# A hand-ordered two-layer decoder on one core: the same segments of every stage, issued in another sequence on each engine, with other PSUM banks for the tiles

## The chip, the cores and the metric

The kernel runs on one core of a Trainium2 chip. The metric is the device time of one execution in microseconds (us), as the median of several executions. Everything is one launch: all weights and inputs come from HBM, and the result goes back to HBM.

## What is computed

Eight sequences (batches, b = 0 to 7) of 256 rows by 256 columns in float32 go through two decoder layers of three blocks each. After each block the block's output is added to its input and the sum is layer-normalized. Cut to what matters:

```python
x = _layernorm(x + causal_conv(x, filt))              # layer 0 "attention": a long filter
x = _layernorm(x + cross_attention(x, ctx))           # 16 heads of 64, 116 text keys and 4 image keys, LoRA on q, k, v, o
x = _layernorm(x + mixture_of_experts(x))             # 8 experts, top 2, GELU
x = _layernorm(x + selective_scan(x))                 # state-space block: 512 channels, 16 states
x = _layernorm(x + cross_attention2(x, ctx))          # 16 heads of 16, 120 keys
x = _layernorm(x + attention(fff_q(x), fff_k(x), fff_v(x)))   # q, k, v from three tree-routed nets of 16 leaves
```

The selective scan is the one part with a recurrence over the 256 rows: `h = exp(dt*A)*h + dt*x*B`, `y = h*C`, for each of 16 states.

## The kernel before

**Stages.** The work is cut into stages, named by a letter. Z is the setup, done once: it adds the LoRA products to Wq, Wk, Wv and Wo, computes keys and values of both cross attentions for all batches, and stores them in HBM. Its 65 tiles on TensorE end with four key products of the second layer (`kk`, L1252) and eight value products (`vv0` to `vv7`, L1257), which VectorE takes out of PSUM with an addition (L932). Then there are, for each batch b: A (filter, first cross attention), B (experts), N (input projections, four-tap convolution, projection to dt, B and C), D (dt), S (the 16 scans), E (output projection of the scan block), X (second cross attention), F (tree nets and last attention). A1 is stage A of batch 1, and so on. A batch goes through A, B, N, D, S, E, X, F in this sequence; different batches overlap.

**Segments.** Every engine has for every stage a Python generator (`pe_A`, `dve_A`, `act_A`, `pool_A`, `sp_A` and so on) that issues a few instructions and yields; what lies between two yields is called a segment here. On TensorE (PE) stage A has 24 segments: `conv` (L1281 to L1283), `x1T` (four transposes, L1207), `q0` to `q3` (L1295), four of scores (L1314), `PT00` to `PT03` (transposed probabilities, L1333), `O00` and `O01` (L1350), `PT10` to `PT13`, the first half of `y1` (L1323), `O10`, `O11`, and the second half of `y1`. On VectorE (DVE) it has 14: `conv` (addition and statistics), `x1` (normalization, L888), eight of row maxima (L958 to L960), two of sums (L967 to L970), `y1` and `x2`. Stage F has 24 segments on PE: `x5T`, `node` (L1539), `selT` (L1547), then for each of three nets four hidden tiles (L1562 and L1564) and two halves of an output (L1575, L1577), then `S3`, `P3T`, `y4`. Between `node` and `selT` VectorE walks the tree (about ten small instructions, L1153 to L1165). N on PE is `xrT`, `u0`, `u1`, `skip0`, `skip1` (L1424) and `dbc` (L1434); on DVE two segments of convolution taps (L1049, L1054), and `bc3` (L1061 to L1067). D on PE is two tiles (L1443); ScalarE makes softplus of them, and VectorE `dtx` (L1073, L1075).

**The scan stage.** S has 16 segments on PE, each of two small products that broadcast B and C over the partitions (L1453, L1454). On VectorE it has 48 in series: an input product (`in`, L1091), the scan over 128 by 1024 elements (`scan`, L1099) and an output product (`out`, L1106) for each state. ScalarE makes exp(dt*A) ahead of each scan (L781), and GpSimd adds up the outputs (L583). The eight S stages follow one another: VectorE runs S1 after S0, because buffers and the order say so.

**What sets the sequence.** Each engine runs its instructions strictly in the order written out. Five strings, SP_ORDER, POOL_ORDER, ACT_ORDER, DVE_ORDER and PE_ORDER, list the segments: `S0:4` means the next four segments of S0. A segment that has to wait holds up all that stands behind it in its string. A sixth string, BANKS, gives the PSUM bank of each tile in the order of PE_ORDER; the semaphore counts of all waits follow from these strings.

```python
for _s, _b, _n in coming(PE_ORDER):
    for _name in FILLS[_s][_n]:
        _k = int(next(_bank))
        PLACE[_s, _b, _name] = (_k, _turns[_k])
        _turns[_k] += 1
...
def write_out(order, parts):
    for stage, b, _ in coming(order):
        next(parts[stage, b])
```

A tile waits until the tile before it in its bank has been emptied (`vacant`), and its reader waits until it is filled. Weights of the experts and of the tree nets go through two shared buffers, FW1 and FW2 (1 MB each), loaded by SyncE (SP) in `load_net` for each net in the order in which PE takes the nets. SP also stores the setup's products and loads the keys and values of each batch.

Of the kernel before, what the change touches and what calls it, by code (L numbers as in the profile page):

```python
# [67 lines left out]
def four(s):  # L68
# [27 lines left out]
    Z A0:7 A1:6 B0 Z D0 A1 S0:2 A2 S0 A2 S0:5 A2:2 B1 A2:2 S0:6 A2 A3:2 S0:6 A3:3 B2 A3 S0:6 A3 S0:4 A4 S0:2 D1 E0  # L96
    S1:2 X0 S1:4 A4 S1:12 X0 A4:3 B3 A4 S1:8 A4 S1:2 A5 S1:4 A5 D2 S2:2 E1 X1 S2:18 X1 A5:3 F0 A5 B4 S2:6 A5 S2:2 A6
    S2:4 A6 D3 S3:2 E2 X2 S3:20 X2 F1 A6:3 B5 A6 S3:10 D4 A6 E3 S4:2 X3 S4:2 A7 S4:8 A7 S4:10 X3 S4:2 F2 A7:3 B6 A7
    S4:8 D5 E4 A7 S5:2 X4 S5:18 F3 X4 S5:6 B7 S5:6 D6 E5 S6:2 X5 S6:16 F4 S6:2 X5 S6:12 D7 S7:2 E6 X6 S7:14 F5 S7:2 X6
    S7:14 E7 X7 F6 X7 F7  # L100
"""
ACT_ORDER = """
    Z:5 A0 Z:4 A0 Z A0:2 Z A0:2 Z A0:3 Z A0:3 Z A0:2 Z A0 Z:2 A0:4 Z:2 A0 Z A0:3 Z A0:2 Z A0:2 Z:10 B0 Z B0 A1:2 Z A1
    B0 Z A1:3 Z A1:2 Z A1:3 Z A1:2 Z A1:2 Z:4 A1:2 Z A1 N0 A1:2 N0:4 A1:3 D0:2 A1 D0 A1:2 S0 A1 S0:2 B1 S0 B1:2 S0
    A2:4 S0 A2:3 S0 A2:13 N1 A2 N1:2 S0 A2:4 N1:2 A2:2 D1:2 S0 D1 S0 B2:2 A3 S0 A3:3 B2 A3:3 S0 A3:8 S0 A3:10 S0 N2 A3
    S0 A3 S0 N2:2 S1 B3 S1 B3:2 S1 N2:2 S1 X0 D2:3 S1 X0 S1 X0:2 A4 X0:2 S1 X0:2 A4:2 S1 X0:2 A4 X0 A4 X0 S1 X0:2 S1
    A4:2 X0:4 S1 A4:5 X0 A4 S1 A4:2 F0 A4:8 F0:2 S1 A4:3 S1 N3 A4 F0 S1:2 F0:3 N3:2 S2 F0 S2 F0:3 B4 A5 S2:2 F0 X1 N3
    X1 S2 N3 B4 F0:2 D3:2 S2 D3 X1:2 F0:2 S2 A5:2 X1:2 S2 A5:2 X1:2 S2 X1:2 F0 X1:3 S2 X1 B4 X1 S2 X1 A5 X1:2 A5:4
# [1584 lines left out]
```

How the kernel before makes its waits and increments, by code:

```python
            def sp_Z():  # L422
                for n, name in enumerate(STAGED):
                    s = n % SLOTS
                    sp.wait_ge(*emptied("Z", 0, name))
                    if name[:2] == "vi":
                        f = int(name[2])
                        for b in range(NB):
                            src = Stage[IPA * b:IPA * (b + 1), s, :]
                            sp.dma_start(v0_all[b, TEXT:KEYS, f * 512:(f + 1) * 512], src).then_inc(slot_stored[s], 16)
                        sp.wait_ge(*emptied("Z", 0, V_FILLS[0][f]))
                        sp.dma_start(V[TEXT:KEYS, f * 512:(f + 1) * 512], Stage[0:IPA, s, :]).then_inc(vi0_stored, 16)
                    elif name[:2] == "kk":
                        m, f = int(name[2]), int(name[3])
# [6 lines left out]
                    else:  # L441
                        b, f = int(name[1]), int(name[2])
                        sp.dma_start(v0_all[b, 0:TEXT, f * 512:(f + 1) * 512], Stage[0:TEXT, s, :]).then_inc(slot_stored[s], 16)
                    yield name
                for b, name in enumerate(V2_FILLS):
                    sp.wait_ge(*emptied("Z", 0, name))
                    sp.dma_start(v2_all[b], V2s[b % 2].rearrange("j h d -> j (h d)")).then_inc(v2_stored[b % 2], 16)
                    yield name
# [19 lines left out]
            def load_net(n, w1_, w2_):  # L468
                if n:
                    sp.wait_ge(*filled(*layer1(NETS[n - 1])))
                sp.dma_start(FW1[:], w1_.rearrange("(k p) n -> p k n", p=P)).then_inc(fw1_loaded, 16)
```

## Time and profile before

| | us |
|---|---|
| median of 3 runs | 1503.95 |
| lowest and highest run | 1503.55, 1505.15 |
| the profiled execution, its own time | 1502.97 |
| its span, first to last instruction | 1501.0 |

The profile comes from one execution. Busy times are shares of its span; PE is TensorE's matmuls, DVE VectorE, ACT ScalarE, POOL GpSimd, SP SyncE. The granted clock is TensorE's: 1.00 means 2.4 GHz and 0.5 means 1.2 GHz. L numbers are lines of the kernel before; in the changed kernel the same code stands two lines higher, because two of the strings are a line shorter in all. Four marks are used to divide the time: the start of the first VectorE instruction of S0 (195.7 us, L1091), of S1 (377.0), of S2 (526.6) and of S6 (1111.1).

### The profile page before, as it was taken

The page shows a single profiled execution, that of the slowest core. Times are in us where ns is not written, and L with a number is a line of the kernel's source. Part 1 is how long each engine was busy: PE and PEld are TensorE (multiplying, and loading weights), DVE is VectorE, ACT ScalarE, POOL GpSimd, SP SyncE. Part 2 cuts the span into 40 slices and gives each one's busy share as a digit, 9 for nine tenths or more (in the row PEclk, how much of TensorE's full clock was granted, in tenths as well). Part 3 has the DMA queues.
Part 4 walks back from the last instruction along what each step waited for, and adds up shares of the span by engine and source line. Part 5 has one row for each costly group of instructions (what it writes and reads, how often), then busy time and mean ns, then how long its engine had stood idle before and what let it go on. Part 6 is the DMA issues. An engine that isn't in the chain of part 4 may idle for free.

```text
span 1501.0 us, 19741 instructions
## 1 busy us (share of the span) xinstructions
PE 1357.8 (90%) x7056; PEld 1014.0 (68%) x7056; DVE 1102.5 (73%) x1711; ACT 753.1 (50%) x1845; POOL 479.8 (32%) x370
## 2 busy tenths in 40 slices
...
PEclk6899987988886999999979999999899879889798
...
DMA packets 72137, 101.09 MB, mean 67 GB/s; under 512 B 16298, under 2 KB 58322, under 8 KB 72042
## 3 DMA queue, kind: packets, MB, share of 16 engines
...
## 4 chain that ended last, share of the span: by engine, by line
PE 73%; DVE 13%; issue 9%; ACT 2%; DMA 1%; SPq 0%; POOL 0%; DVEq 0%; POOLq 0%; ACTq 0%
PE ps L1562 11%; PE ps L1575 6%; PE ps L1406 4%; PE ps L1508 4%; PE ps L1295 4%; PE ps L1380 3%; PE ps L1577 3%; PE ps L1424 3%; PE ps L1564 3%; PE ps L1323 2%; PE ps L1314 2%; PE ps L1490 2%; PE ps L1267 2%; DVE hs L1099 2%; PE ps L1500 2%
## 5 line engine op out<-in xcount | busy, mean ns | idle before, releaser
L583 POOL TENSOR_TENSOR acc<-acc,hs 128x512 f32<-128x512 f32 x256 | 334.9, 1330 | 482.3 <-DVE hs L1099 478.0
L1099 DVE TENSOR_TENSOR_SCAN hs<-dA,hs 128x1024 f32<-128x1024 f32 x128 | 300.8, 2350 | 0.9 <-ACT dA L781 0.7
L781 ACT ACTIVATE dA<-dt,Aneg 128x255 f32<-128x255 f32 x512 | 217.3, 503 | 76.1 <-DVE hs L1099 72.5
L1562 PE MATMUL ps<-x5T,FW 128*128 128x256 f32 x768 | 218.4, 408 | 6.7 <-issue 5.7
L1091 DVE TENSOR_TENSOR hs<-dtx,ps 128x1024 f32<-128x1024 f32 x128 | 154.2, 1205 | 15.1 <-PE ps L1454 13.7
L1562 PEld LDWEIGHTS ps<-x5T,FW 128*128 128x128 f32 x768 | 133.6, 193 | 44.4 <-issue 17.6
L1106 DVE TENSOR_TENSOR hs<-hs,ps 128x1024 f32<-128x1024 f32 x128 | 155.8, 1217 | 2.7
L524 POOL TENSOR_TENSOR rstd<-var,half 128x2 f32<-128x2 f32 (+1 forms) x48 | 47.3, 985 | 308.1 <-DVE var L884 307.7
L837 ACT ACTIVATE hid<-ps,Cols 128x256 f32<-128x256 f32 x192 | 80.5, 478 | 120.3 <-PE ps L1564 119.9
L1575 PE MATMUL ps<-hid,FW 128*128 128x256 f32 x512 | 117.1, 382 | 4.3 <-issue 4.3
L1575 PEld LDWEIGHTS ps<-hid,FW 128*128 128x128 f32 x512 | 95.2, 190 | 19.6 <-issue 7.6
L615 ACT ACTIVATE PT<-ps 120x512 f32<-120x512 f32 x128 | 70.7, 602 | 57.9 <-PE ps L1333 36.7
L553 POOL TENSOR_TENSOR Pr<-Pr,rden 128x928 f32<-128x928 f32 x32 | 55.6, 1752 | 118.6 <-DVE Pr L970 118.6
L684 ACT ACTIVATE Pr<-ps,nmx 128x116 f32<-128x116 f32 x256 | 68.6, 381 | 27.0 <-DVE Pr L960 26.9
L808 ACT ACTIVATE Pr<-ps,nmx 128x120 f32<-128x120 f32 x256 | 67.8, 373 | 19.3 <-DVE nmx L1131 19.1
L958 DVE TENSOR_REDUCE nmx<-ps 128x4 f32<-128x464 f32 x64 | 40.6, 634 | 39.4 <-PE ps L1314 39.4
L1380 PE MATMUL ps<-x2T,FW 128*128 128x256 f32 x256 | 68.9, 422 | 0.0
L1508 PEld LDWEIGHTS ps<-V,PT 120*128 120x128 f32 x512 | 66.2, 210 | 2.6 <-issue 1.1
L1508 PE MATMUL ps<-V,PT 120*128 120x17 f32 x512 | 66.4, 275 | 0.6 <-ACT PT L615 0.3
L1295 PE MATMUL ps<-x1T,Wq 128*128 128x256 f32 x256 | 66.0, 408 | 0.8 <-ACT x1T L615 0.7
L1131 DVE TENSOR_REDUCE nmx<-ps 128x4 f32<-128x480 f32 x64 | 39.1, 651 | 37.5 <-PE ps L1490 37.3
L1207 PE MATMUL ps<-ident,R 128*128 128x128 f32 x128 | 24.3, 324 | 46.4 <-DVE R L888 45.7
...
## 6 DMA issues: line engine op xcount, KB each, us to landing
FW<-in_fw SPq DMA_DIRECT2D x48, 1024.0 KB, 5.4
FW<-in_w SPq DMA_DIRECT2D x16, 1024.0 KB, 5.8
...
```

Source lines behind the costliest of these rows:

```text
L583: nc.gpsimd.tensor_tensor(a2, a2, hs[:, (NS * b + n) % 3, 2 * h:2 * h + 2], ALU.add).then_inc(added, 1)
L615: return nc.scalar.activation(dst, src, ACT.Copy)
L781: last = nc.scalar.activation(dA[:, n % 2, m, 1:T], d[:, m, 1:T], ACT.Exp, scale=Aneg[:, m, n:n + 1])
L837: last = nc.scalar.activation(hid[:, m], bank("F", b, f"hid{j}{g}")[:, (m % 2) * T:(m % 2 + 1) * T], ACT.Relu, bias=col("f_b1", MF * j + m))
L1091: link(vec.tensor_tensor(hs[:, k % 3], dtx[:], bc(n)[:, 0:1, :].broadcast_to([P, NM, T]), ALU.mult))
L1099: vec.tensor_tensor_scan(h1, dA[:, n % 2].rearrange("p m t -> p (m t)"), h1, 0.0, ALU.mult, ALU.add)\
L1106: vec.tensor_tensor(h, h, bc(n)[:, 1:2, :].broadcast_to([P, NM, T]), ALU.mult)\
L1295: last = mm(bank("A", b, f"q{g}")[:, (m % 2) * T:(m % 2 + 1) * T], Wq[:, k, m * P:(m + 1) * P], x1T[:, k], start=k == 0, stop=k == 1)
L1380: last = mm(bank("B", b, f"h{g}")[:, (e % 2) * T:(e % 2 + 1) * T], FW1[:, k, e * EF:(e + 1) * EF], x2T[:, k], start=k == 0, stop=k == 1)
L1508: last = mm(bank("X", b, f"o{t}")[:, h * (DH1 + 1):(h + 1) * (DH1 + 1)], PT[:, h], V2[:, h], start=True, stop=True)
L1562: mm(h, FW1[:, k, m * P:(m + 1) * P], x5T[:, k], start=k == 0, stop=False)
L1575: mm(dst, FW2[:, m, o * P:(o + 1) * P], hid[:, m], start=m == 0, stop=False)
```

## The change

Only the six strings change. All generators, shapes, operations and buffers stay, and so does the number of instructions of every kind. As an example one line of each kind:

```diff
 PE_ORDER = """
-    A0 Z:15 A0 Z:7 A0 Z:2 A0:2 Z A0:2 Z A0 Z A0 Z:2 A0 Z:5 A0:4 Z A0:4 Z A0:5 Z A0 Z:8 A1 Z B0 Z B0:2 A1 B0 A1 Z A1 B0
+    Z:15 A0 Z:8 A0 Z A0:2 Z A0:2 Z A0 Z A0 Z A0:2 Z:5 A0:2 Z:2 A0:11 Z A0 Z:4 B0 Z B0:6 Z B0:4 Z:2 B0:2 Z:3 N0 Z N0:4
...
 SP_ORDER = """
-    L:2 B0:2 Z:11 A1 Z:4 A1 Z:12 B1 Z:3 A2 Z:4 B1 Z:4 A2 Z:7 X0:2 B2:2 A3:2 B3 A4 B3 A4 F0 X1 F0 X1 A5:2 F0:4 B4:2
+    L B0:2 L Z:12 A1 Z:2 A1 Z:6 B1 Z:3 B1 Z:22 X0:2 A2:2 B2 A3 B2 A3 B3 A4 B3 A4 F0 X1 F0 X1 F0 A5 F0:3 A5 B4:2 X2:2
...
 BANKS = """
-    0123456701234567 0123456701234567 0123456710234567 0213402135607213 4605213746052137 4605234601753426
+    0123456701234567 0123456701234567 0123456701346701 2531246701254670 1234675012346750 1234675012346750
```

What moves, counted in segments between the marks (the first instruction of S0, S1, S2 and S6 on the engine named):

- Ahead of S0 PE ran 22 of A1's 24 segments, 59 of the 65 setup tiles and A0, B0, N0 and D0. Now it runs one segment of A1 (`conv`) and all 65 setup tiles there. A1's other 21 come after S0 has begun, and so do ten of A1's segments on VectorE (maxima and sums); four of the setup's additions on VectorE, which came after, now come ahead.
- From S0 to S2 VectorE gains those ten and loses the four, and it loses A4's last two segments (`y1`, `x2`) and A5's first two (`conv`, `x1`). All else there is the same. PE gains A1's 21 and four hidden tiles of F0 there, and loses the setup's last six tiles, A4's last eleven segments and A5's `conv`.
- From S2 to S6 PE gains A4's last eleven segments, A5's `conv` and one segment of F4 (half of an output), and loses four hidden tiles of F0 and one tile of N7 (`u1`). VectorE gains the four segments of A4 and A5 that it lost before S2, and nothing else.
- From S6 on the segments on both engines are the same but for one tile of N7 and one half output of F4, in slightly other sequence.
- On SP the load of B0's expert weights (2 MB) comes ahead of the group of weights that has the scan block's.

**First place: PE around the end of N0 and the start of S0.** L1350 and L1333, L1323 are A1's, L1257 the setup's `vv` products, L1443 is D0, L1453 and L1454 S0. Before:

```order
L1424 MATMUL ps<-xrT,Win 128x256 x8
L1424 MATMUL ps<-xrT,Wsk 128x256 x8
L1350 MATMUL ps<-PT,V 64x128 x8
L1333 MATMUL ps<-ident,Pr 120x128 x8
L1434 MATMUL ps<-xs,Wdbc 96x256 x4
L1333 MATMUL ps<-ident,Pr 120x128 x4
L1257 MATMUL ps<-R 120x256 x2
L1443 MATMUL ps<-low 128x256 x4
L1333 MATMUL ps<-ident,Pr 120x128 x4
L1323 MATMUL ps<-Wo,qT 128x256 x8
L1350 MATMUL ps<-PT,V 64x128 x8
```

With the change (L1250 is `kk`, L1255 `vv`, L1279 to L1281 A1's `conv`, L1432 N0's `dbc`, L1441 D0, L1451 and L1452 S0):

```order
L1422 MATMUL ps<-xrT,Wsk 128x256 x8
L1265 MATMUL ps<-Wv,R 120x512 x10
L1250 MATMUL ps<-R 128x480 x8
L1255 MATMUL ps<-R 120x256 x16
L1279 MATMUL ps<-R,Toep 128x256
L1280 MATMUL ps<-R,Toep 128x256
L1281 MATMUL ps<-R,Toep 128x256
L1432 MATMUL ps<-xs,Wdbc 96x256 x4
L1441 MATMUL ps<-low 128x256 x4
L1451 MATMUL ps<-bc_0,Sel 128x256
L1452 MATMUL ps<-bc_0,Sel 128x256
```

All `vv` products now stand between `skip1` and `dbc` of N0, and A1's score, probability and output segments stand behind S0's first three.

**Second place: VectorE there.** L888 is `x3`, L932 the addition that empties a `vv` tile, L1049 and L1054 the taps of N0, L1061 to L1067 `bc3`, L1073 the first of D0. Before:

```order
L888 TENSOR_SCALAR R<-R,mv,rstd 128x256 x2
L932 TENSOR_TENSOR x4T<-ps,Rows 120x16x16
L1049 TENSOR_SCALAR xs<-Uin,Cols 128x256 x2
L1054 SCALAR_TENSOR_TENSOR xs<-Uin,Cols,xs 128x256 x6
L1049 TENSOR_SCALAR xs<-Uin,Cols 128x256 x2
L1054 SCALAR_TENSOR_TENSOR xs<-Uin,Cols,xs 128x256 x6
L1061 TENSOR_TENSOR mb<-ps,bc_0 32x256
L1065 CAST bc_0<-mb 32x256
L1067 TENSOR_TENSOR bc_0<-mb,bc_0 32x256
L932 TENSOR_TENSOR x5T<-ps,Rows 120x16x16
L1073 SCALAR_TENSOR_TENSOR dt<-dt,Uin 128x1024
```

With the change (two lines higher; L939 and the three after it are A1's `conv`):

```order
L886 TENSOR_SCALAR R<-R,mv,rstd 128x256 x2
L930 TENSOR_TENSOR x4T<-ps,Rows 120x16x16
L930 TENSOR_TENSOR x5T<-ps,Rows 120x16x16
L1047 TENSOR_SCALAR xs<-Uin,Cols 128x256 x2
L1052 SCALAR_TENSOR_TENSOR xs<-Uin,Cols,xs 128x256 x6
L1047 TENSOR_SCALAR xs<-Uin,Cols 128x256 x2
L1052 SCALAR_TENSOR_TENSOR xs<-Uin,Cols,xs 128x256 x6
L939 TENSOR_TENSOR R<-ps,R 128x512
L874 BN_STATS bn<-R 128x6 x2
L878 BN_AGGR mv<-bn 128x2 x2
L882 TENSOR_SCALAR var<-mv 128x2
L930 TENSOR_TENSOR x4T<-ps,Rows 120x16x16
L1059 TENSOR_TENSOR mb<-ps,bc_0 32x256
```

Two `vv` additions now stand ahead of N0's taps, where one stood, and A1's `conv` stands between the taps and `bc3`.

**Third place: PE between `node` and `selT` of F2.** L1539 is `node`, L1547 `selT`. Before (L1406 and L1407 are B5, L1333 and L1350 A6):

```order
L1539 MATMUL ps<-Nw,x5T 128x45 x4
L1406 MATMUL ps<-FW,hid 128x256 x8
L1407 MATMUL ps<-B,mb 128x256
L1406 MATMUL ps<-FW,hid 128x256 x8
L1407 MATMUL ps<-B,mb 128x256
L1333 MATMUL ps<-ident,Pr 120x128 x16
L1350 MATMUL ps<-PT,V 64x128 x16
L1333 MATMUL ps<-ident,Pr 120x128 x8
L1547 MATMUL ps<-ident,lv 48x128 x2
```

With the change (L1537 is `node`, L1545 `selT`; between them a tile of A6's queries, one of its scores, and half of D4's L1441):

```order
L1537 MATMUL ps<-Nw,x5T 128x45 x4
L1293 MATMUL ps<-x1T,Wq 128x256 x4
L1312 MATMUL ps<-Kc,qT 128x120 x8
L1441 MATMUL ps<-low 128x256 x2
L1545 MATMUL ps<-ident,lv 48x128 x2
```

Far less work stands between the two segments. F0, F1 and F3 change in the same way.

## Rows read from the trace of the kernel before

**Rows 1.** Page: busy time of each engine; granted TensorE clock in 40 slices
```profile
PE 1357.8 (90%) x7056; PEld 1014.0 (68%) x7056; DVE 1102.5 (73%) x1711; ACT 753.1 (50%) x1845; POOL 479.8 (32%) x370
...
PEclk6899987988886999999979999999899879889798
```

**Rows 2.** Windows between the marks; first line names the columns
```profile
core 0: us, PE busy (x) PEld busy (x) DVE busy (x) ACT busy (x) POOL busy (x), PEclk, DMA share, GB/s
0.00:193.00 193.00, 182.04 (x843) 119.89 (x844) 67.24 (x174) 78.03 (x191) 23.17 (x25) 0.90 0.47 131
195.70:377.00 181.30, 143.69 (x818) 117.36 (x815) 158.56 (x267) 92.11 (x217) 64.70 (x48) 0.85 0.17 52
377.00:526.60 149.60, 125.23 (x664) 96.78 (x662) 134.29 (x201) 82.30 (x200) 57.37 (x44) 0.82 0.12 37
526.60:1111.10 584.50, 562.46 (x3101) 433.42 (x3101) 517.59 (x785) 342.58 (x839) 227.93 (x172) 0.96 0.20 63
1111.10:1501.00 389.90, 341.72 (x1620) 244.37 (x1618) 222.21 (x286) 155.74 (x396) 106.59 (x83) 0.90 0.19 61
```

**Rows 3.** Timeline of DVE, 175 to 197 us: start, duration, line, operation
```profile
176.06 0.74 DVE L1049 TENSOR_SCALAR xs<-Uin,Cols 128x256 f32<-128x256 f32 x2 [1.90 <-ACT Uin L615]
...
180.23 2.71 DVE L1054 SCALAR_TENSOR_TENSOR xs<-Uin,Cols,xs 128x256 f32<-128x256 f32 x6
...
186.67 0.42 DVE L932 TENSOR_TENSOR x5T<-ps,Rows 120x256 f32<-120x256 f32 x1
...
195.70 1.21 DVE L1091 TENSOR_TENSOR hs<-dtx,ps 128x1024 f32<-128x1024 f32 x1
```

**Rows 4.** Groups by line, PE matmuls: busy us, mean ns, idle before
```profile
L1562 PE MATMUL ps<-x5T,FW 128*128 128x256 f32 x768 | 218.4, 408 | 6.7 <-issue 5.7 <-DVE nsel L1171 1.0
...
L1575 PE MATMUL ps<-hid,FW 128*128 128x256 f32 x512 | 117.1, 382 | 4.3 <-issue 4.3
...
L1295 PE MATMUL ps<-x1T,Wq 128*128 128x256 f32 x256 | 66.0, 408 | 0.8 <-ACT x1T L615 0.7
...
L1323 PE MATMUL ps<-Wo,qT 128*128 128x256 f32 x256 | 58.1, 380 | 0.5 <-ACT qT L615 0.5
...
L1314 PE MATMUL ps<-Kc,qT 64*128 64x120 f32 x512 | 40.4, 306 | 3.3 <-DVE hid L1027 2.5 <-ACT x5T L615 0.8
...
L1333 PE MATMUL ps<-ident,Pr 128*120 128x128 f32 x256 | 37.2, 297 | 9.3 <-POOL Pr L553 9.3
...
L1350 PE MATMUL ps<-PT,V 120*64 120x128 f32 x512 | 34.8, 285 | 0.0
...
L1424 PE MATMUL ps<-xrT,Wsk 128*128 128x256 f32 x128 | 28.9, 379 | 0.0
...
L1207 PE MATMUL ps<-ident,R 128*128 128x128 f32 x128 | 24.3, 324 | 46.4 <-DVE R L888 45.7 <-DVE R L1182 0.7
...
L1281 PE MATMUL ps<-R,Toep 128*128 128x256 f32 x16 | 5.6, 432 | 4.7 <-DMA ident<-in_ident_in 4.7
...
L1257 PE MATMUL ps<-R 96*120 96x256 f32 x32 | 7.9, 385 | 0.0
```

**Rows 5.** Windows in which DVE works on segments of A0 alone
```profile
68.70:87.20 18.50, 18.50 (x84) 9.37 (x85) 13.02 (x32) 11.98 (x46) 3.44 (x3) 1.00 0.30 81
106.20:110.00 3.80, 3.80 (x15) 2.33 (x14) 2.59 (x8) 1.24 (x5) 0.71 (x1) 1.00 0.19 53
```

**Rows 6.** Timeline of PE at three waits, with the releaser
```profile
371.11 1.12 PE L1207 MATMUL ps<-ident,R 128*128 128x128 f32 x4 [9.35 <-DVE R L888]
...
475.00 1.12 PE L1207 MATMUL ps<-ident,R 128*128 128x128 f32 x4 [7.83 <-DVE R L888]
...
1210.13 0.59 PE L1547 MATMUL ps<-ident,lv 128*48 128x128 f32 x2 [3.25 <-issue]
```

**Rows 7.** Page, DMA issues; and timeline of DVE near 60 us
```profile
FW<-in_w SPq DMA_DIRECT2D x16, 1024.0 KB, 5.8
...
59.79 0.87 DVE L923 TENSOR_SCALAR Win<-Win,Cols 128x512 f32<-128x512 f32 x2
```

More of the change, by code:

```diff
@@ L95 @@
 POOL_ORDER = """
[L96 to L100, printed above, removed]
+    Z A0:7 B0 Z D0 A1:2 S0:2 A1:4 S0:6 A1 A2:2 S0:6 A2:2 B1 A2:2 S0:6 A2 A3:2 S0:6 A3:4 B2 S0:4 A3 S0:2 D1 A4 E0 X0
@@ L104 @@
[L104 to L108, printed above, removed]
@@ new lines @@
+    B1 A2 B1:4 A2:4 S0 A2:3 B1 A2 B1 S0:3 N1 S0:2 N1 S0:2 N1 S0:2 A2 S0 A2 A3 S0 A3 B2 S0 B2 S0:6 A3:2 B2 S0 A3:2 B2:4
+    A3:5 S0 A3 B2:2 S0:3 D1 S0 A3 S0 A3 S1 A4 E0 S1:2 B3 S1 E0 N2 E0 N2 B3 S1:2 X0:2 S1 B3 S1 X0:2 B3:3 S1 B3 X0:2
+    S1:2 A4 X0:2 S1:3 B3 N2 S1 X0 S1 B3 S1:2 X0 S1:4 X0 S1:3 A4:2 X0 S1 A4:2 F0 S1 A4 F0 A4 S1:8 A4:3 S1 A4 S1:10 D2
+    S1:2 S2 E1 S2:3 N3:2 E1 S2 N3 S2:2 E1 S2:3 A4 S2:2 X1:2 S2 A4 A5 S2 X1 B4 X1 S2 B4 A5 S2:3 X1 B4 X1 S2 B4:4 F0
+    X1:2 S2:5 B4 S2 B4 X1 S2 F0 S2 F0 X1 S2:3 X1 S2 X1 S2:3 F1 A5:2 S2 F1 S2:9 A5:2 S2:3 D3 S2 S3 E2 A5:2 N4 E2 N4 E2
```

108 lines of the change are left out of this document (55 added, 53 removed).

## The prediction, made before the changed kernel had run

> **What bounds the kernel now.** I read the page's first two parts, then windows between the scan stages, then the chain and the waits. TensorE is busy 90% of the span, VectorE 73%, GpSimd 32% [rows 1], so TensorE looks like the bound. The windows say that this holds only in part [rows 2]. Up to S0 TensorE is busy 182.0 of 193 us and VectorE 67. From S0 to S2 (195.7 to 526.6, 330.9 us) VectorE is busy 158.6 + 134.3 = 292.9 us and idle 38.0, while TensorE's 268.9 busy us fall at a mean clock of 0.85 and 0.82, so that stage ends by VectorE. From S2 to S6 (584.5 us) TensorE is busy 562.5, idle only 22.0, and VectorE 517.6: TensorE ends it. After S6 both thin out, and nothing but a tile or two differs there, so I cost the time from S6 on at nothing. The cover is that F5 to F7, X5 to X7 and S6 and S7 stand in nearly the old sequence; without it the waits between `x5T` and `selT` of the last batches would show.
>
> No operation is added or removed. The question is what each stage must hold, and what waits the new rows make. The marks are counted on VectorE; the profiled execution took 1502.97 us, 1.0 under the median of 1503.95.
>
> **Ahead of S0: -9.7.** On TensorE 21 segments of A1 leave this part: `x1T` 4 matmul records of 0.19 us, queries 32 of 0.26, scores 64 of 0.079, eight transposed tiles of 4 records of 0.145, three `O` tiles of 16 of 0.068, half of `y1` 16 of 0.227, busy time by count [rows 4]. That is 0.8 + 8.3 + 5.0 + 4.6 + 3.3 + 3.6 = 25.6 us. Six `vv` tiles come in, each 4 records of 0.247: 5.9. So S0's first tile could stand 19.7 us earlier, at 193.0 - 19.7 = 173.3; these means hold half-clock stretches too, so the gain may be 17, and 176 is the other end. But the chain through VectorE does not move that far. The taps of N0 now wait behind two `vv` additions, and the second `vv` tile is followed on TensorE by six more (5.9), by `conv` (6 records of 0.35, 2.1), `dbc` and D0 (8 records each, taken at the 0.226 of N's other tiles [rows 4], 1.8 each). So it ends 11.6 us before S0's first tile, between 161 and 164. Two additions of 0.42 us bring 162 to 165; the taps took from 176.06 to 182.94, 6.9 us [rows 3], so they end between 169 and 172, and S0's first VectorE instruction came 12.8 us after them [rows 3]. A1's `conv` and statistics, about 2 us, now stand in between. That makes 184 to 187; I take 186 instead of 195.7. The later `vv` additions before D0 each wait for a store by SP; their cover is the 12.8 us between the taps and S0, which ScalarE and TensorE set.
>
> **S0 to S2 on VectorE: +6.1.** It gains ten segments of A1 and loses four `vv` additions, `y1` and `x2` of A4, `conv` and `x1` of A5. Ten such segments of A0 were 13.0 us of busy time and `y1` with `x2` 2.6 [rows 5]; `conv` with `x1` are the same operations, 2.6; four `vv` additions of 0.42 [rows 3] are 1.7. 13.0 - 1.7 - 2.6 - 2.6 = +6.1. With the 38.0 us of idle time as they were, the stage takes 337.0. TensorE has to do more there as well: +25.6 of A1, -5.9, minus A4's last eleven segments (five transposed tiles 2.9, four `O` 4.4, `y1` 7.3: 14.5) and A5's `conv` 2.1, and four hidden tiles of F0 more (8 records of 0.284 and some 0.6 of small ones: 2.9 each, 11.5). That is +14.6, 283.5 in 337: 84% where it was 81%. Its cover is VectorE's load, and the first rival is what happens if that cover is too thin.
>
> **S2 to S6 on TensorE: +7.4.** It gains those eleven segments, 14.5, `conv` 2.1, half an output of F4 (16 records of 0.229 and 0.7 for the rest, 4.4), and loses 11.5 of F0 and `u1` of N7 (8 of 0.226, 1.8). 14.5 + 2.1 + 4.4 - 11.5 - 1.8 = 7.7 by means that hold half-clock records; at 0.96 of the clock I take 7.4. VectorE gains 5.2, with 66.9 us idle to hide them. Bounds: nothing if the 22.0 us of TensorE's idle time take it up, 7.7 + 22 if VectorE adds waits of its own as often as TensorE has now. The row of busy time is nearest, since 96% leaves little room.
>
> **New short covers: +2.** With the tree's `selT` right behind `node`, TensorE waited 3.25 us even where VectorE was free to walk the tree [rows 6]. Before, F0 to F3 had a whole group of segments in between; now there is one score tile (1.3 us) in F0, about 3 in F1, 4.3 in F2 and 4 in F3. Against 3.25 that leaves 2 us in F0 (in the part that VectorE ends), nothing to 1 in the others, and one scan of 2.3 us in VectorE's way adds up to that much each time: 0 to 9 us together, 2 taken, as most of the time VectorE is due at the tree's place. The other sign exists too: B3's `x2T` waited 9.35 us and F0's `x5T` 7.83 [rows 6], and both now have 5 to 8 us of other segments in front. Both lie in the part that VectorE ends, so I count them at nothing.
>
> A step past a queue: SP now issues B0's two expert loads (1 MB each, 5.8 us to landing) ahead of the group with the scan's weights, which VectorE first needs at 59.8 us [rows 7]. Some 6 to 12 us of the DMA's start-up traffic are passed; the additions there come no earlier than before, because TensorE's 15 setup tiles are first. I take nothing; if they were late, A0's maxima behind them would be, up to 5 us.
>
> **Sum.** -9.7 + 6.1 + 7.4 + 2.0 = +5.8. 1502.97 + 5.8 = 1508.8 us, 0.3% over the median. A difference of 0.2% (3 us) is about what a measurement of this kernel can tell from none.
>
> The page Perfetto Trace Analysis of the Trainium skill (Optimization Strategy) says that where the busiest engine changes over time, interleaving those regimes can improve performance. The new order takes setup products out of S0's stage, so by that rule the time should come out worse than by counting alone; the first rival is this case.
>
> **Rival 1, TensorE becomes the bound before S2.** After S0 has begun, A1 runs on TensorE almost alone: `x1T`, queries, scores, maxima, exponentials, sums and GpSimd's normalization one after another, with only single tiles of S0 between. While it waits its clock drops: from S0 to S2 the mean was 0.83 where it idled, against 0.96 in the full stage [rows 2]. If TensorE's added 14.6 us and the 4 us behind the new `selT` waits do not fit beside VectorE, the stage costs +18.6 instead of +6.1: 1508.8 + 12.5 = 1521.3. It decides from the point where TensorE is busy over about 95% of a stage. For it: TensorE is at 84% there by busy time already and rises. Against it: 84% is not 95%.
> The page TensorE: Matmul & The Clock Gate of the Trainium skill (Why this matters for your kernels) asks for no idle gaps between matmul bursts, for the clock falls back; the trace agrees, 0.82 and 0.96 being the means of the stages with and without them.
>
> **Rival 2, faster: fewer waits on the path.** If B3's and F0's waits, 17.1 us together, were on the path after all (TensorE late, VectorE then idle: it was idle 38.0 us in that part), their new covers take them away: -9.7 + 6.1 - 17.1 + 7.4 = -13.3, that is 1489.7. For it: VectorE's waits there end by TensorE. Against it: VectorE was busy 89% of the part, and the new `selT` and A1 waits come in their stead.
>
> **Rival 3, nothing to see.** The same total work, the same scans in series, the same end: the start's 9.7 us are given back by S2 and S6 (+6.1 and half of 7.4), and 1502.97 + 0.1 = 1503.1 remains. For it: both orders fill both engines. This is also the case that the change does little.
>
> **Chances.** The forecast 0.35 (own range 1504 to 1514), rival 1 0.20 (1514 to 1530), rival 2 0.33 (1485 to 1500), rival 3 0.12 (1500 to 1507). Slower by over 0.2% (above 1507): most of the forecast and rival 1, 0.49. Within 0.2%: 0.17. Faster: 0.34. Cases of both signs hold the chance, so the range takes nearly all: 1487 to 1528.
>
> **What would show it.** The first VectorE instruction of S0 near 186, that of S2 near 523, that of S6 near 1117, and 390 us from there. TensorE's idle time before L1545 above 15.4 in all. Wrong if S0 starts after 190, if S0 to S2 takes under 325 or over 345, or if S2 to S6 takes under 585. If that part is short with TensorE's idle time well under 22, rival 2's kind of gain was there; if VectorE's idle time from S0 to S2 rises above 45 while TensorE's busy time passes 285 at a lower clock, it was rival 1.

## The result: 1467.6 us, a ratio of 0.976, against a forecast of 1508.8

The changed kernel took 1467.57 us (median of 4 runs, 1465.93 to 1470.56), the kernel before 1503.75 beside it (1500.89 to 1505.15): ratio 0.9764, interval 0.9741 to 0.9787, 36 us faster. That lies outside the range on record.

The page of the changed kernel, its busy line, the granted clock and the chain that ended last:

```profile
PE 1350.9 (92%) x7056; PEld 1007.3 (69%) x7056; DVE 1095.6 (75%) x1711; ACT 752.8 (51%) x1845; POOL 480.8 (33%) x370
...
PEclk9999979988977999999999999999999799789799
...
PE 60%; DVE 24%; issue 11%; DMA 2%; POOL 2%; ACT 1%; SPq 0%; DVEq 0%; POOLq 0%; ACTq 0%
```

The chain of the kernel before reads:

```profile
PE 73%; DVE 13%; issue 9%; ACT 2%; DMA 1%; SPq 0%; POOL 0%; DVEq 0%; POOLq 0%; ACTq 0%
```

The path that ended last lies less on TensorE than before (60% against 73%) and more on VectorE (24% against 13%).

Windows of the changed kernel between the same marks (the columns are those of [rows 2]):

```profile
0.00:190.40 190.40, 173.04 (x685) 112.00 (x686) 59.14 (x150) 64.22 (x147) 16.28 (x21) 0.95 0.47 133
190.40:375.00 184.60, 153.34 (x978) 125.54 (x976) 168.72 (x288) 107.45 (x266) 67.78 (x53) 0.89 0.17 50
375.00:515.60 140.60, 125.82 (x652) 94.94 (x653) 126.53 (x192) 80.93 (x201) 57.44 (x41) 0.87 0.13 43
515.60:1088.70 573.10, 562.82 (x3176) 433.49 (x3175) 518.62 (x801) 345.48 (x843) 235.88 (x175) 0.98 0.21 66
1088.70:1468.60 379.90, 335.90 (x1570) 241.31 (x1568) 222.60 (x286) 154.69 (x393) 103.46 (x83) 0.89 0.19 60
```

Against [rows 2] the start is 5.3 us shorter, S0 to S2 5.7 (330.9 to 325.2), S2 to S6 11.4, the rest 10.0: 32.4 in all, the difference of the two spans. TensorE's own account gives the same 32.4 us: its busy time fell by 6.9 (1357.8 to 1350.9) and its idle time by 25.5 (143.2 to 117.7). VectorE's idle time fell by 25.5 as well. None of this is less work, for both kernels have 7056 matmul records. From S0 to S2 TensorE even issued 1630 of them (978 + 652) where it had 1482 (818 + 664), and from S2 to S6 3176 against 3101, both in less time.

These windows come from one execution each. The traces of the runs below hold the same sequences again, and show how far a window repeats. The table has the range in us, and in brackets the number of traces. A kernel that leaves work out counts only in stretches that keep all of theirs. A kernel that mixes the two orders counts only in stretches that are wholly of one order, follow a stretch of the same order, and hold the same TensorE records as in that order.

| stretch | old order | new order |
|---|---|---|
| ahead of S0 | 193.7 to 198.4 (9) | 189.1 to 191.7 (5) |
| S0 to S2 | 330.8 to 330.9 (3); with other banks 335.4 to 336.4 (3) | 325.2 (1); with other banks 326.8 and 327.0 (2) |
| S2 to S6 | 582.3 to 589.0 (6) | 573.1 to 577.9 (5) |
| S6 to the end | 384.8 to 396.6 (7) | 371.8 to 379.9 (5) |

No range touches its neighbour, so all four stretches did get shorter; by how many us each is known only to within the width of its ranges.

The part after S0 had to be longer by my working and is shorter. Where did the waits go? Groups by line in the changed kernel (line, form, count, busy us, mean ns, then the idle time before them and its releaser):

```profile
L1205 PE MATMUL ps<-ident,R 128*128 128x128 f32 x128 | 23.0, 309 | 18.3 <-DVE R L886 18.1 <-DVE hs L1104 0.2
...
L1545 PE MATMUL ps<-ident,lv 128*48 128x128 f32 x16 | 4.0, 341 | 11.0 <-issue 10.8
...
L1089 DVE TENSOR_TENSOR hs<-dtx,ps 128x1024 f32<-128x1024 f32 x128 | 153.7, 1201 | 3.0 <-PE ps L1452 1.6 <-POOL acc L581 1.2
...
L1114 DVE SCALAR_TENSOR_TENSOR R<-R,ps 128x512 f32<-128x512 f32 x8 | 5.4, 678 | 5.8 <-PE ps L1461 5.8
```

and the last two in the kernel before:

```profile
L1091 DVE TENSOR_TENSOR hs<-dtx,ps 128x1024 f32<-128x1024 f32 x128 | 154.2, 1205 | 15.1 <-PE ps L1454 13.7 <-POOL acc L583 1.2
...
L1116 DVE SCALAR_TENSOR_TENSOR R<-R,ps 128x512 f32<-128x512 f32 x8 | 5.5, 683 | 23.3 <-PE ps L1463 23.3
```

TensorE's wait for normalized rows fell from 46.4 us [rows 4] to 18.3. VectorE's wait for the scan's broadcasts fell from 15.1 to 3.0, and that for the scan's output projection (`my`, segment E) from 23.3 to 5.8. The broadcasts' wait is the one that repeats badly: six other traces of the old order have 17.4 to 26.0, while four of the new one have 3.0 to 3.3. Some waits of VectorE rose, that for the expert stage's output from 7.9 to 10.7 and that for `y1` from 20.9 to 22.7. On the whole they fell on both sides, TensorE's for VectorE and VectorE's for TensorE. That leaves several stories, and most of the experiments went to telling them apart.

### The profile page after: what moved, and what is told of

Its sections match the earlier page's. It is cut to its first block, busy times and chain, and to the rows that moved or that the text cites. A ratio compares the mean times of both kernels' runs of the same rounds, so it can differ in the third digit from the quotient of the medians.

```text
span 1468.6 us, 19739 instructions
## 1 busy us (share of the span) xinstructions
PE 1350.9 (92%) x7056; PEld 1007.3 (69%) x7056; DVE 1095.6 (75%) x1711; ACT 752.8 (51%) x1845; POOL 480.8 (33%) x370
## 4 chain that ended last, share of the span: by engine, by line
PE 60%; DVE 24%; issue 11%; DMA 2%; POOL 2%; ACT 1%; SPq 0%; DVEq 0%; POOLq 0%; ACTq 0%
PE ps L1560 8%; PE ps L1573 5%; DVE hs L1097 5%; PE ps L1506 4%; DVE hs L1089 3%; PE ps L1321 3%; PE ps L1404 3%; PE ps L1575 3%; DVE hs L1104 2%; PE ps L1378 2%; PE ps L1293 2%; DVE xs L1052 2%; PE ps L1498 2%; PE ps L1265 2%; PE ps L1488 2%
## 5 line engine op out<-in xcount | busy, mean ns | idle before, releaser
L581 POOL TENSOR_TENSOR acc<-acc,hs 128x512 f32<-128x512 f32 x256 | 324.4, 1289 | 479.0 <-DVE hs L1097 474.7
L1560 PE MATMUL ps<-x5T,FW 128*128 128x256 f32 x768 | 224.9, 417 | 7.4 <-DVE nsel L1169 5.2
L1560 PEld LDWEIGHTS ps<-x5T,FW 128*128 128x128 f32 x768 | 137.6, 199 | 46.1 <-issue 17.6
L551 POOL TENSOR_TENSOR Pr<-Pr,rden 128x928 f32<-128x928 f32 x32 | 60.9, 1925 | 56.8 <-DVE Pr L968 56.8
L1562 PEld LDWEIGHTS ps<-nsel,Sel 48*64 48x64 bf16 x384 | 20.4, 103 | 67.1 <-issue 67.1
L1293 PE MATMUL ps<-x1T,Wq 128*128 128x256 f32 x256 | 62.6, 395 | 2.5 <-ACT x1T L613 2.4
L1378 PE MATMUL ps<-x2T,FW 128*128 128x256 f32 x256 | 64.1, 404 | 0.0
L1173 DVE TENSOR_REDUCE mx<-ps 128x2 f32<-128x512 f32 x8 | 5.5, 683 | 77.4 <-PE ps L1587 77.4
```

The lines of the kernel that those rows point to most:

```text
L581: nc.gpsimd.tensor_tensor(a2, a2, hs[:, (NS * b + n) % 3, 2 * h:2 * h + 2], ALU.add).then_inc(added, 1)
L1293: last = mm(bank("A", b, f"q{g}")[:, (m % 2) * T:(m % 2 + 1) * T], Wq[:, k, m * P:(m + 1) * P], x1T[:, k], start=k == 0, stop=k == 1)
L1378: last = mm(bank("B", b, f"h{g}")[:, (e % 2) * T:(e % 2 + 1) * T], FW1[:, k, e * EF:(e + 1) * EF], x2T[:, k], start=k == 0, stop=k == 1)
L1560: mm(h, FW1[:, k, m * P:(m + 1) * P], x5T[:, k], start=k == 0, stop=False)
```

## Experiments

### Banks alone, order alone

My rule gives each tile, in TensorE's order, the bank whose last reader ended first in the trace. `b_banks` is the kernel before with banks by that rule, `a_banks` the changed orders with banks by it.

The first line of BANKS, for `b_banks` against before and for `a_banks` against the changed kernel (the ones after it differ likewise):

```diff
-    0123456701234567 0123456701234567 0123456710234567 0213402135607213 4605213746052137 4605234601753426
+    0123456701234567 0123456701234567 0123456710234567 0213402135607213 4605213476052134 7605237601345726
...
-    0123456701234567 0123456701234567 0123456701346701 2531246701254670 1234675012346750 1234675012346750
+    0123456701234567 0123456701234567 0123456701346701 2531246701254670 1234670512346701 2536470125364701
```

> The five orders of the kernel before, word for word, with PSUM banks given by another rule: each tile of PE's order takes the bank that was emptied first in the trace of before. Three theories of the 36 us. Waits: the new order covers TensorE's waits with other segments; banks alone do nothing, 1500 to 1508 us. Banks: the new bank string lets tiles go on earlier; then this one should gain as well, at least 10 us, under 1494. Start: what matters is the order ahead of S0; 1500 to 1508 here.

> The changed kernel's orders with banks given by the same rule from its own trace. Waits and start: 1465 to 1471 us, as with the banks of the change. Banks: the change's own banks were part of the gain, over 1475.

`b_banks` took 1506.1 us, ratio 1.0017 [0.9999, 1.0036]; `a_banks` 1471.4, 0.9796 [0.9776, 0.9817]. The banks by this rule change the old order's time by less than the measurement can tell (the interval holds 1), and the changed order keeps its gain with them; so the order gives the gain. Within the kernel they are not neutral: from S0 to S2 the old order took 335.4 us with them, where it has 330.9 in [rows 2]. All hybrids and moves below have banks by this rule, so `b_banks`, and not the kernel before, is the kernel that differs from them in the order alone.

### Which stretch of the order

In the hybrids one order is used up to a mark, and from there the other, on all five engines, each segment once. `b0_a` begins as before and changes at S0; `a0_b` is the reverse; 2 and 6 stand for the marks of S2 and S6. The seam of `b0_a` in GpSimd's table:

```diff
-    Z A0:7 A1:6 B0 Z D0 A1 S0:2 A2 S0 A2 S0:5 A2:2 B1 A2:2 S0:6 A2 A3:2 S0:6 A3:3 B2 A3 S0:6 A3 S0:4 A4 S0:2 D1 E0
+    Z A0:7 A1:6 B0 Z D0 S0:8 A1 A2:2 S0:6 A2:2 B1 A2:2 S0:6 A2 A3:2 S0:6 A3:4 B2 S0:4 A3 S0:2 D1 A4 E0 X0 S1:8 B3 A4
```

> The order of before for all segments that had ended at S0's start (195.7 us), the changed order for all that is left. Waits: the gain lies after S0 (the profile of the change puts 5.3 us ahead of S0's start, 5.7 between S0 and S2, 11.4 between S2 and S6, 10.0 after), so 1470 to 1480. Start: the gain is lost, 1495 to 1508.

> The other way round: the changed order up to S0's start (190.4 us), then that of before. A1's 21 segments on TensorE then come after S0's start, in the old sequence. Waits: 1495 to 1510, with A1's waits and without the new covers. Start: 1468 to 1485.

> The order of before up to S2's start (526.6 us), the changed order for what is left. By the profile's parts 21.4 of the 32.4 us lie after S2: if they come from the sequence after S2 alone, 1476 to 1486. If they are paid for ahead of S2 (work put forward so that the later stages have less to do), 1495 or more.

> The changed order up to S2's start (515.6 us), then that of before. Sequence after S2 alone: 11 us of gain at most, 1488 to 1496. Work put forward: under 1485.

> The order of before up to S6's start (1111.1 us), then the changed one. S6 to the end took 389.9 us before and 379.9 in the change, though both hold nearly the same segments. If that is the sequence there, 1491 to 1497; if it is how much was done ahead of the mark, 1500 to 1506.

> The changed order up to S6's start (1088.7 us), then that of before. Sequence: 1475 to 1480. What was done ahead of the mark: 1466 to 1471.

| switch at | before, then changed | changed, then before |
|---|---|---|
| S0 | 1468.9, 0.9776 [0.9758, 0.9794] | 1535.9, 1.0229 [1.0203, 1.0254] |
| S2 | 1489.4, 0.9884 [0.9834, 0.9934] | 1509.4, 1.0045 [1.0030, 1.0060] |
| S6 | 1500.3, 0.9985 [0.9958, 1.0012] | 1483.4, 0.9864 [0.9821, 0.9907] |

First column: the order from S0 on holds the whole gain (`b0_a` is level with the changed kernel), and the new start is worth nothing. Its 5.3 us are work of A1 moved past the mark. From S2 on the order is worth 10 to 25 us by the interval, from S6 on nothing that can be told from zero (the interval holds 1). Against `b_banks`, 1506.1 us, the three are 37, 17 and 6 us, the last with overlapping intervals.

The second column does not add up to that. With the new order up to S0 the kernel is slower than with none of it, and with the new order up to S2 it has given back everything (1509.4, which is not clear of `b_banks`). The old order expects A1 done before S0; behind the new start, A1's remaining segments come first, and S0 begins at 212.9 us instead of 195.7. All three of this column were slower than either of their two theories allowed, and `b2_a` fell between its two. A stretch of an order is only good behind the stretch it was made for, so these kernels locate the gain but don't split it into terms. After S6 the new order alone brings nothing, but going back to the old one there costs 12 to 16 us (`a6_b` against `a_banks` and the changed kernel). The window from S6 to the end in `a6_b`:

```profile
1093.70:1482.50 388.80, 336.55 (x1570) 242.74 (x1569) 221.98 (x286) 154.60 (x393) 106.50 (x83) 0.89 0.18 59
```

and in `b0_a`, whose orders are the new ones from S0 on:

```profile
1085.80:1461.10 375.30, 331.04 (x1570) 237.13 (x1568) 222.72 (x286) 154.41 (x393) 103.14 (x83) 0.90 0.19 61
```

Both have 1570 matmul records left at S6, the kernel before 1620 [rows 2]. TensorE's lead of 50 records was worth something only to a tail that was ordered for it: with the lead and the new tail this stretch took 371.8 to 379.9 us in five traces, with the lead and the old tail 388.8, which lies among the old order's 384.8 to 396.6.

### Giving the named waits back one by one

Two theories so far: E, VectorE stands before short tiles that TensorE has queued too late (23.3 and 15.1 us); N, TensorE stands before rows that VectorE has not normalized. Each can be tried by moving a few segments in TensorE's table only. `b_my`, for one batch, and `b_cov`'s two places:

```diff
 PE_ORDER, b_my: E1, one of the moves by 1 to 3 segments for E1 to E7
-    A4 X0 A4 X0 S1 X0 F0:2 A4:2 S1 A4:6 F0:2 A4:3 S1 A4:2 N3 F0 S1 N3:2 A4 S1 F0:2 S1 A5 F0:2 S2 F0:2 S2 F0:2 B4 A5 F0
-    S2 E1 N3:2 F0 X1 F0 S2 X1 F0 N3 B4 S2 F0 D3:2 X1 A5 F0 A5 S2 A5:2 X1 S2 F0 X1 S2 F0 X1 B4 S2 B4 X1:3 B4 S2 X1:2 B4
+    A4 X0 A4 X0 S1 X0 F0:2 A4:2 S1 A4:6 F0:2 A4:3 S1 A4:2 N3 F0 S1 N3:2 A4 S1 F0:2 S1 A5 F0:2 S2 F0:2 S2 F0:2 B4 E1 A5
+    F0 S2 N3:2 F0 X1 F0 S2 X1 F0 N3 B4 S2 F0 D3:2 X1 A5 F0 A5 S2 A5:2 X1 S2 F0 X1 S2 F0 X1 B4 S2 B4 X1:3 B4 S2 X1:2 B4
...
 PE_ORDER, b_cov
-    S0 B2 A3 B2 A3:2 B2 A3 S0 B2 A3 S0 B2 A3 B2:4 A3:2 B2 A3 B2 A3:5 S0 A3:6 N2 S0 A3 N2:2 A3 S0 A3 S0 A4 S1 B3:3 S1
+    S0 B2 A3 B2 A3:2 B2 A3 S0 B2 A3 S0 B2 A3 B2:4 A3:2 B2 A3 B2 A3:5 S0 A3:6 N2 S0 A3:2 S0 A3 S0 N2:2 A4 S1 B3:3 S1
...
-    A4 X0 A4 X0 S1 X0 F0:2 A4:2 S1 A4:6 F0:2 A4:3 S1 A4:2 N3 F0 S1 N3:2 A4 S1 F0:2 S1 A5 F0:2 S2 F0:2 S2 F0:2 B4 A5 F0
+    A4 X0 A4 X0 S1 X0 A4:4 F0:2 S1 A4:4 F0:2 A4:3 S1 A4:2 N3 F0 S1 N3:2 A4 S1 F0:2 S1 A5 F0:2 S2 F0:2 S2 F0:2 B4 A5 F0
```

> The kernel before, with one thing changed: on TensorE the output projection tile of the scan (L1463), for which VectorE waits after each scan group, stands one to three segments earlier for batches 1 to 7 (before, TensorE reached it 2.5 to 7.5 us after VectorE had its input ready). Theory E (the gain is VectorE's time standing before that tile's reader): VectorE waits there 24.6 us in all before, at least 4.1 + 3.2 + 7 of them in the stretch from S6 on that VectorE fills; so 7 to 15 us faster, 1489 to 1497, and S6 to the end 380 to 384 instead of 389.9. Theory N (what counts is TensorE's own waits for normalized rows, which this leaves alone): within 3 us of the kernel before.

> As b_my, and besides it the nine pairs of scan broadcast matmuls (L1453, L1454) for which VectorE stood 1.2 to 2.3 us each stand up to three segments earlier on TensorE. Theory E+S (TensorE delivers short tiles too late for a VectorE that has nothing else): 3 to 10 us faster than b_my alone, in all 10 to 22 us faster than the kernel before. Theory N: within 3 us of the kernel before. If b_mybc equals b_my, the broadcast waits were 1 to 2 us each that VectorE would have stood through anyway.

> The kernel before, with cover for two of TensorE's waits and nothing else: the two N2 tiles (L1424) that stood between A3's outputs now stand ahead of B3's x2T, and four of A4's transposed tiles (L1333) that stood behind F0's node now stand ahead of F0's x5T. Before, TensorE waited 9.35 and 7.83 us there. Cover is 3.6 and 2.4 us. Theory N (those waits are on the path): 4 to 6 us faster, 1498 to 1500, and TensorE's waits at the two places shorter by about the cover. Theory E+S: within 2 us of the kernel before, since VectorE ends the part from S0 to S2.

> b_mybc and b_cov together: a few TensorE segments in other places, everything else as before. If the three kinds of waits are the whole gain, about 25 us faster than the kernel before and within 8 of the changed kernel (1467 to 1480). If the gain comes from the sequence as a whole (TensorE's work spread otherwise over the stages), these few moves give under half of it: over 1485.

All four are slower than the kernel before: `b_my` 1529.4, 1.0176 [1.0155, 1.0197]; `b_mybc` 1519.0, 1.0105 [1.0084, 1.0126]; `b_cov` 1511.6, 1.0045 [1.0029, 1.0061]; `b_all` 1524.7, 1.0138 [1.0114, 1.0162]. Both theories miss, in sign. Part of it is the banks: against `b_banks` the four are 23, 13, 5.5 and 19 us slower. The groups of `b_my`:

```profile
L1116 DVE SCALAR_TENSOR_TENSOR R<-R,ps 128x512 f32<-128x512 f32 x8 | 5.4, 677 | 5.8 <-PE ps L1463 5.8
...
L1091 DVE TENSOR_TENSOR hs<-dtx,ps 128x1024 f32<-128x1024 f32 x128 | 154.3, 1205 | 30.0 <-PE ps L1454 28.7 <-POOL acc L583 1.2
...
L1463 PE MATMUL ps<-Wout,gate 128*128 128x256 f32 x128 | 31.3, 399 | 9.5 <-DVE gate L1113 9.5
```

and two of them in `b_banks`, which has the order unmoved:

```profile
L1091 DVE TENSOR_TENSOR hs<-dtx,ps 128x1024 f32<-128x1024 f32 x128 | 154.3, 1206 | 26.0 <-PE ps L1454 24.7 <-POOL acc L583 1.2
...
L1463 PE MATMUL ps<-Wout,gate 128*128 128x256 f32 x128 | 29.6, 384 | 0.0
```

The aimed wait is exactly as short as in the changed kernel, 5.8 us, but TensorE now waits 9.5 us for VectorE's gate, where it had waited for none. The broadcasts' wait is 30.0 us; at most some 4 us of that are the move's doing, since `b_banks` has 26.0 without it. From S6 on the kernel takes 15.4 us more than in [rows 2], most of it as TensorE's busy time (351.0 against 341.7) at a clock of 0.88:

```profile
1122.20:1527.50 405.30, 350.97 (x1620) 251.79 (x1618) 222.80 (x286) 155.97 (x396) 106.41 (x83) 0.88 0.18 59
```

`b_mybc` shortens the broadcasts' wait too, to 12.4 us, and is still 15 us slower than before. `b_cov`, the smallest of the four, is 8 us slower than before, but only 5.5 slower than `b_banks`, with intervals that overlap. It shows the same on TensorE's side; its timeline of PE at the two places:

```profile
372.37 1.12 PE L1207 MATMUL ps<-ident,R 128*128 128x128 f32 x4 [5.12 <-DVE R L888]
...
476.35 3.71 PE L1333 MATMUL ps<-ident,Pr 128*120 128x128 f32 x16 [7.68 <-POOL Pr L553]
```

B3's wait fell from 9.35 [rows 6] to 5.12 and F0's from 7.83 to nothing, but the four tiles put ahead of F0 waited 7.68 themselves for GpSimd's normalized rows. The aimed waits fell and others came up: in the moves tried here, moving a segment moved the wait. Of the 17.2 us of waits at the two places `b_cov` left 12.8, so theory N was tried in part. Single moves with every other table as it was don't show what the new sequence does as a whole.

### Taking work off one engine

So I asked directly what the two parts are bound by, with kernels that leave work out. In `cut_pe_early` the queries of A2 and A3 and the first expert layers of B1 to B3 are summed over half their depth; in `cut_dve_early` the product with C covers half of the channels in S0 and S1. `cut_pe_mid` halves the depth of the first layer in F1 and F2, `cut_dve_mid` does L1106's cut in S3 and S4. `cut_both_early` has both early cuts, and `a_cut_both` has them in the changed kernel.

```diff
-                        for k in range(ND):
+                        for k in range(1 if b in (2, 3) else ND):
                             last = mm(bank("A", b, f"q{g}")[:, (m % 2) * T:(m % 2 + 1) * T], Wq[:, k, m * P:(m + 1) * P],
-                                      x1T[:, k], start=k == 0, stop=k == 1)
+                                      x1T[:, k], start=k == 0, stop=k == (0 if b in (2, 3) else 1))
...
-                            for k in range(ND):
+                            for k in range(1 if b in (1, 2) else ND):
                                 mm(h, FW1[:, k, m * P:(m + 1) * P], x5T[:, k], start=k == 0, stop=False)
...
-                    vec.tensor_tensor(h, h, bc(n)[:, 1:2, :].broadcast_to([P, NM, T]), ALU.mult)\
+                    hp = h[:, 0:NM // 2 if b in (0, 1) else NM]
+                    vec.tensor_tensor(hp, hp, bc(n)[:, 1:2, :].broadcast_to([P, hp.shape[1], T]), ALU.mult)\
```

> The kernel before with half of the matmuls left out of A2's and A3's queries (L1295: 32 records less, 0.26 us each) and of B1's to B3's first expert layer (L1380: 48 less, about 0.23 us each), so these products use only half of their depth: 19 us less of TensorE work, all between S0 and S2. Theory P (as predicted, VectorE ends that part): 0 to 4 us faster. Theory T (TensorE sets the pace there too, and VectorE's 89% only looks full): 15 to 19 us faster, and S0 to S2 at 312 to 316. Theory M (each waits for the other by turns, so work off either gives about half): 7 to 12 us faster.

> The kernel before with VectorE's product of states and C (L1106, 1.22 us) done on half of the channels for batches 0 and 1 (the other half stays unmultiplied): 32 instructions of about 0.6 us, 18 to 19 us less of VectorE work between S0 and S2. Theory P: 15 to 19 us faster, S0 to S2 at 312 to 316. Theory T: 0 to 4 us faster. Theory M: 7 to 12 us faster.

> The kernel before with half of the first-layer matmuls (L1562) left out for batches 1 and 2 of the forest (48 records less per batch, 0.23 us each): 22 us less of TensorE work, nearly all between S2 and S6. Theories P and T: 18 to 22 us faster and S2 to S6 at 562 to 567. Theory M: 9 to 14 us faster.

> The kernel before with L1106 on half of the channels for batches 3 and 4: 18 to 19 us less of VectorE work between S2 and S6. Theories P and T (TensorE ends that part): within 3 us of the kernel before. Theory M: 7 to 12 us faster.

> The kernel before with both early cuts: half the matmuls left out of A2's and A3's queries and B1's to B3's first expert layer, and L1106 on half of the channels for batches 0 and 1. Theory M (the two engines set S0-S2 by turns, and work off one only becomes waiting for the other): S0 to S2 12 to 17 us shorter, 314 to 319. Theory H (the sequence of handoffs through several engines sets it, whatever either is busy with): S0 to S2 within 5 us of 330.9.

> The changed kernel with the same two cuts. Theory M: S0 to S2 12 to 17 us shorter than its 325.2. Theory H: within 5 us. If the changed order has taken the handoffs off the path, so that it is nearer to the work of its engines than the old one, it gains more from the cuts than cut_both_early does.

The window from S0 to S2 in the kernel before, in one piece:

```profile
195.70:526.60 330.90, 268.92 (x1480) 214.14 (x1476) 292.85 (x466) 174.40 (x417) 122.07 (x92) 0.83 0.15 45
```

in `cut_pe_early`:

```profile
194.40:523.50 329.10, 261.16 (x1402) 204.35 (x1398) 292.19 (x466) 174.25 (x417) 122.03 (x92) 0.80 0.15 45
```

in `cut_dve_early`:

```profile
198.40:529.30 330.90, 272.16 (x1475) 217.64 (x1472) 278.76 (x466) 172.46 (x413) 121.44 (x92) 0.83 0.15 44
```

and in `cut_both_early`:

```profile
195.10:513.80 318.70, 252.52 (x1393) 199.08 (x1390) 279.40 (x467) 172.16 (x413) 121.52 (x92) 0.83 0.15 45
```

This stretch repeats well: `cut_pe_mid` and `cut_dve_mid`, which leave its work whole and have the same order and banks, took 330.9 and 330.8 us for it, at a clock of 0.83.

Some 80 TensorE records less make the part 1.8 us shorter. Estimated at 19 us of work, they lowered TensorE's busy time by 7.8 only, at a granted clock that fell from 0.83 to 0.80. VectorE's cut came to 14.1 us (18 to 19 expected) and shortened the part by nothing. Both together: 12.2 us.

Theory P (VectorE ends the part) asked for 312 to 316 us in `cut_dve_early`, theory T (TensorE does) for the same in `cut_pe_early`; both fall. Theory M as first put, that work off either engine gives about half, asked for 7 to 12 us from each cut alone and misses as well. What came true is its later form, put on record for `cut_both_early`: the two engines set the length by turns, and work taken from one alone mostly becomes waiting for the other; that asked for 314 to 319, and 318.7 came. Theory H, that the handoffs set the length whatever the engines are busy with, asked for within 5 us of 330.9 and falls. All this rests on one execution of each cut kernel.

The timed runs say it less sharply: `cut_pe_early` 1499.4, 0.9972 [0.9954, 0.9989]; `cut_dve_early` 1501.5, 0.9976 [0.9957, 0.9996]; `cut_both_early` 1493.3, 0.9939 [0.9917, 0.9960]. As ratios these are 4.2, 3.6 and 9.2 us, all three clear of 1, and 9.2 can't be told from the sum of the other two. So VectorE's cut did give something over the whole kernel, and that the pair gives more than its parts is shown for the stretch, not for the total. Each is far below the work that was left out, 19 and 14 us. The profiled execution of `cut_both_early` gave 12 us back after S6, against the 384.8 to 384.9 of the other four cut kernels of the old order, at a lower clock (0.89 where they have 0.92).

From S2 to S6 `cut_pe_mid` reads:

```profile
525.80:1102.80 577.00, 548.17 (x3005) 418.28 (x3005) 518.05 (x785) 341.67 (x839) 226.26 (x172) 0.94 0.20 64
```

and `cut_dve_mid`:

```profile
525.50:1116.20 590.70, 570.56 (x3101) 439.56 (x3101) 503.34 (x786) 341.92 (x839) 227.48 (x172) 0.94 0.20 63
```

VectorE's cut gives nothing there, as expected: 1502.9, 0.9998 [0.9971, 1.0026]. TensorE's cut gives 7.5 of 22 us against [rows 2] in the profiled execution, where theories P and T expected 18 to 22; other traces of the uncut stretch have 582.3 to 589.0, so it may be 5 to 12. Its timed runs went from 1489.6, the profiled one, to 1512.8, median 1508.1 (1505.5 without the slowest), 1.0034 [1.0007, 1.0061]. So neither cut gives its full effect there; whether the two engines set that part by turns as well was not tried with both cuts, and by how much a cut of TensorE helps stays inconclusive.

In the changed order the same two early cuts take S0 to S2 from 325.2 to 318.0 us. That is 7.2, between theory M's 12 to 17 and theory H's "within 5", and less than the old order's 12.2. The kernel takes 1457.5, 0.9692 [0.9675, 0.9709], 10 us under the changed kernel, about as much as the 9 us in the old order. That the changed order would gain more from the cuts is not shown.

## Why the prediction was wrong

The failed step is one that stands under all terms: a stage was taken as the busy time of one engine plus that engine's idle time "as they were", so that work moved in could only make it longer. The prediction's lower bound for S2 to S6 was "nothing". From S0 to S2 the cuts show that neither engine's work alone sets the length, and in both stretches idle time fell by more than the added work: TensorE's from 62.0 to 46.0 us before S2, and from 22.0 to 10.3 between S2 and S6. Idle time was not a constant to be carried over; the order decided it.

**Ahead of S0, -9.7: measured -5.3.** The sign was right. The chain was as described, but the first `vv` addition ahead of the taps came at 165.5 and the taps then waited 3.31 us for ScalarE's copy (1.90 in [rows 3]), ending at 176.8 where 169 to 172 was forecast. S0 started at 190.4, just past the bound that the prediction set itself. `b0_a` shows that even these 5.3 us were worth nothing to the whole.

```profile
165.46 0.42 DVE L930 TENSOR_TENSOR x4T<-ps,Rows 120x256 f32<-120x256 f32 x1 [25.75 <-PE ps L1255]
...
169.96 0.74 DVE L1047 TENSOR_SCALAR xs<-Uin,Cols 128x256 f32<-128x256 f32 x2 [3.31 <-ACT Uin L613]
...
190.35 1.21 DVE L1089 TENSOR_TENSOR hs<-dtx,ps 128x1024 f32<-128x1024 f32 x1
```

**S0 to S2 on VectorE, +6.1: measured -5.7.** VectorE's busy time rose by 2.4, TensorE's by 10.3 (14.6 forecast) at a clock of 0.88 instead of 0.83. The count of what comes in was sound in sign on both engines. What it left out was that VectorE's idle time fell from 38.1 to 30.0 and TensorE's by twice that. The clock was 0.88 and 0.87 in the three traces of the new order, against 0.82 and 0.83 in the old.

**S2 to S6 on TensorE, +7.4: measured -11.4.** This is the largest miss. TensorE did do more (75 records), yet its busy time stayed (562.5, 562.8), as the clock rose from 0.96 to 0.98, and its idle time fell from 22.0 to 10.3. "96% leaves little room" was the sentence that misled: half of those 22 us, and the time that records took at the lower clock, were both room. The plainest piece of it lies between S4 and S6, in the kernel before:

```profile
827.20:1111.10 283.90, 271.80 (x1479) 209.14 (x1478) 252.28 (x381) 163.93 (x398) 111.10 (x85) 0.96 0.21 67
```

and in the changed one:

```profile
808.10:1088.70 280.60, 278.97 (x1584) 216.59 (x1583) 252.64 (x381) 168.06 (x406) 114.80 (x85) 0.98 0.21 66
```

VectorE does the same 381 instructions in both. TensorE issues 105 records more in 3.3 us less, and waits 1.6 us in all instead of 12.1.

**New short covers, +2: the sign was wrong.** The idle time before `selT` fell from 15.4 to 11.0 us instead of rising. B3's and F0's waits did go, as the same paragraph said they could: [rows 6] have 9.35 and 7.83, the changed kernel 0.22 and nothing.

```profile
375.14 0.66 PE L1205 MATMUL ps<-ident,R 128*128 128x128 f32 x4 [0.22 <-DVE R L886]
```

**S6 to the end, nothing: measured -10.0.** It is true that only two tiles are added or gone there, but not that the sequence is nearly the old one: counted in the strings, 45 of the 188 segments that both tables of TensorE have from S6 on stand in another order, and 32 of VectorE's 163. The gain needed both halves: 50 records done by S6 that were still to do in [rows 2], and a tail ordered for that, since `b6_a` has only the second (385.0 us there), `a6_b` only the first (388.8), and neither has the gain.

**The rivals.** Rival 1 did not happen: TensorE's busy time from S0 to S2 was 279.2, under 285, and the clock rose. No run shows its bound of 95%, and S2 to S6, where TensorE was busy 96% of the time, still became shorter. Rival 2 had the right kind, fewer waits on the path, and the right side, but its price was two waits (17.1 us) before S2, while 21.4 of the 32.4 us came after it; and `b_cov`, which shortened these two by 12 us and made a new one of 7.7, gained nothing. That is a weak test of the two waits. Rival 3 fell.

The Trainium skill (Perfetto Trace Analysis, Identifying the Most-Contended Engine) says that the most-contended engine is the one with the highest occupancy, and to optimize it first. Here the measurement differs: VectorE had the highest occupancy from S0 to S2, 89%, and 14.1 us less of its work changed the part by nothing. Perfetto Trace Analysis of the Trainium skill (Optimization Strategy) says that interleaving regimes may improve performance. The trace agrees after S0: 148 more TensorE records stand in the stretch in which VectorE was busiest, and the stretch is shorter. The prediction drew the opposite from that rule, because it looked only at the setup products leaving the stretch.

What stays open: which moves of the new sequence bring the gain. The stretches are known (all from S0 on, each resting on the one ahead of it), the moves are not. Four sets of moves in TensorE's table alone failed; moves in several tables at once were not tried. That the higher clock within a stretch follows from fewer waits, and isn't a cause of its own, is argued from the rows. Over the whole span the record speaks against the clock as the cause: two of the four runs of `b0_a` read 0.914 and 0.915, below the 0.921 that most runs of the kernel before read, and took 1469.5 and 1471.2 us.
